# Row statistics wholly on GpSimd, row sums wholly on VectorE, in a graph layer with two layer norms

### What does this kernel compute?

```python
h = relu(layernorm(x))                        # x: 3327 x 512
x = x + (adj @ (h @ W) + bias)                # adj: 3327 x 3327
h = relu(layernorm(x))
x = x + attention_layer(h)                    # = x + h when adj has no element equal to 1
```

### What does the change do?

GpSimd computes the whole chain from mean and variance to the scale and the shift (`scales`): `var_eps`, a new `minus_mean`, `rstd` and `nmr`. VectorE's `shift` goes, in the main loop and in the tail. The factor H_SCALE is folded into the scale of the main loop's tiles (the square of 1/8 times the variance), so the first tile needs no scaled copies and two instructions lose a constant. In the tail GpSimd adds no rows; VectorE adds those of blocks 0, 1 and 2 at the places shown, and makes the sum of the counts ahead of the last block's end. Block 3 still has no shift: VectorE subtracts its mean.

```diff
                 sp.wait_ge(rows_made[b], 1)
                 sp.dma_start(dram["out"][first:first + rows, :], rows_out[0:rows, b, :]).then_inc(stored[b], 16)
 
+        def scales(pool, at, n, batch, square):
+            of = slice(at, at + n)
+            pool.wait_ge(var_done, batch + 1)
+            nc.gpsimd.tensor_scalar(var_eps[:, of], mv[:, of, 1], EPS, square, ALU.add, ALU.mult).then_inc(eps_added, 1)
+            nc.gpsimd.tensor_scalar(minus_mean[:, of], mv[:, of, 0], -1.0, 1.0, ALU.mult, ALU.mult
+                                    ).then_inc(mean_turned, 1)
+            pool.wait_ge(eps_added, batch + 1)
+            nc.gpsimd.tensor_tensor(rstd[:, of], var_eps[:, of], minus_half[:, 0:n], ALU.pow).then_inc(rstd_done, 1)
+            pool.wait_ge(mean_turned, batch + 1)
+            pool.wait_ge(rstd_done, batch + 1)
+            nc.gpsimd.tensor_tensor(nmr[:, of], minus_mean[:, of], rstd[:, of], ALU.mult).then_inc(stat_done, 1)
+
         def pool_tiles(pool):
             def split_weight(k):
                 pool.wait_ge(w_in, 16)
...
             nc.gpsimd.memset(minus_half[:], -0.5).then_inc(half_made, 1)
             pool.wait_ge(half_made, 1)
             for s, (t, n) in enumerate(STEPS):
-                root(pool, t, n, s)
+                scales(pool, t, n, s, H_SCALE ** -2)
                 if 0 <= s - W_STEP < C:
                     split_weight(s - W_STEP)
             pool.wait_ge(bias_in, 16)
...
                 nc.gpsimd.tensor_tensor(x1[:, b, :], x[:, b, :], bias[:], ALU.add).then_inc(bias_added, 1)
 
         def pool_rows(pool):
-            for b in range(len(BLOCKS)):
-                root(pool, T + b, 1, len(STEPS) + b)
-                if b > 0 and b < LAST:
-                    pool.wait_ge(h2_made, b)
-                    nc.gpsimd.tensor_tensor(rows_out[:, b - 1, :], h2[:, b - 1, :], x1[:, b - 1, :], ALU.add
-                                            ).then_inc(rows_made[b - 1], 1)
+            for b in range(LAST):
+                scales(pool, T + b, 1, len(STEPS) + b, 1.0)
+            at = T + LAST
+            pool.wait_ge(var_done, len(STEPS) + len(BLOCKS))
+            nc.gpsimd.tensor_scalar(var_eps[:, at:at + 1], mv[:, at:at + 1, 1], EPS, 1.0, ALU.add, ALU.mult
+                                    ).then_inc(eps_added, 1)
+            pool.wait_ge(eps_added, len(STEPS) + len(BLOCKS))
+            nc.gpsimd.tensor_tensor(rstd[:, at:at + 1], var_eps[:, at:at + 1], minus_half[:, 0:1], ALU.pow
+                                    ).then_inc(rstd_done, 1)
 
         act_counts = [0]
 
...
                 ring_free(t, n)
                 act.wait_ge(h_made, t + n)
                 bank, slot = C + t % H_RING, t % RING
-                nc.scalar.activation(h_hi[:, slot:slot + n, :], psum[:, bank:bank + n, :], ACT.Copy, scale=H_SCALE
+                nc.scalar.activation(h_hi[:, slot:slot + n, :], psum[:, bank:bank + n, :], ACT.Copy
                                      ).then_inc(h_hi_made, 1)
 
             def adj_high(s):
...
             act.wait_ge(constants, 1)
             nc.scalar.activation(sign[:, 0, 0:1], ones[:], ACT.Copy)
             adj_high(0)
-            act.wait_ge(first_scaled, 2)
-            nc.scalar.activation(h_hi[:, 0, :], x[:, 0, :], ACT.Relu, bias=first_shift[:],
-                                 scale=first_scale[:]).then_inc(h_hi_made, 1)
+            act.wait_ge(stat_done, 1)
+            nc.scalar.activation(h_hi[:, 0, :], x[:, 0, :], ACT.Relu, bias=nmr[:, 0:1],
+                                 scale=rstd[:, 0:1]).then_inc(h_hi_made, 1)
             make_h(0)
             for s, (t, n) in enumerate(STEPS):
                 if s > 0:
...
                 nc.scalar.activation(h2[:, b, :], x1[:, b, :], ACT.Relu, bias=nmr[:, T + b:T + b + 1],
                                      scale=rstd[:, T + b:T + b + 1]).then_inc(h2_made, 1)
 
-        def root(pool, at, n, batch):
-            pool.wait_ge(var_done, batch + 1)
-            nc.gpsimd.tensor_scalar(var_eps[:, at:at + n], mv[:, at:at + n, 1], EPS, 1.0, ALU.add, ALU.mult
-                                    ).then_inc(eps_added, 1)
-            pool.wait_ge(eps_added, batch + 1)
-            nc.gpsimd.tensor_tensor(rstd[:, at:at + n], var_eps[:, at:at + n], minus_half[:, 0:n], ALU.pow
-                                    ).then_inc(rstd_done, 1)
-
-        def shift(dve, at, n, batch):
-            dve.wait_ge(rstd_done, batch + 1)
-            nc.vector.scalar_tensor_tensor(out=nmr[:, at:at + n], in0=mv[:, at:at + n, 0], scalar=-1.0,
-                                           in1=rstd[:, at:at + n], op0=ALU.mult, op1=ALU.mult).then_inc(stat_done, 1)
-
         def dve_tiles(dve):
             def x_spread(t):
                 if t == 0:
...
                 bank, slot = C + t % H_RING, t % RING
                 dve.wait_ge(h_hi_made, s + 1)
                 dve.wait_ge(h_made, t + n)
-                nc.vector.scalar_tensor_tensor(out=h_lo[:, slot:slot + n, :], in0=psum[:, bank:bank + n, :],
-                                               scalar=H_SCALE, in1=h_hi[:, slot:slot + n, :], op0=ALU.mult,
-                                               op1=ALU.subtract).then_inc(h_lo_made, 1)
+                nc.vector.tensor_tensor(h_lo[:, slot:slot + n, :], psum[:, bank:bank + n, :],
+                                        h_hi[:, slot:slot + n, :], ALU.subtract).then_inc(h_lo_made, 1)
 
             nc.vector.memset(zeros[:], 0.0).then_inc(zeros_made, 1)
             nc.vector.memset(ones[:], 1.0)
...
 
             x_spread(0)
             x_variances(0)
-            shift(dve, 0, 1, 0)
-            dve.wait_ge(rstd_done, 1)
-            nc.vector.tensor_scalar(first_scale[:], rstd[:, 0:1], H_SCALE, None, ALU.mult).then_inc(first_scaled, 1)
-            dve.wait_ge(stat_done, 1)
-            nc.vector.tensor_scalar(first_shift[:], nmr[:, 0:1], H_SCALE, None, ALU.mult).then_inc(first_scaled, 1)
             spread_steps = 1
             for s in range(len(STEPS)):
                 ahead = range(spread_steps, max(spread_steps, min(len(STEPS), s + LEAD + 1)))
...
                 for q in ahead:
                     x_variances(q)
                 h_low(s)
-                for q in ahead:
-                    shift(dve, *STEPS[q], q)
             for c in range(C):
                 dve.wait_ge(g_hi_made, c + 1)
                 nc.vector.scalar_tensor_tensor(out=g_lo[:, c, :], in0=g_acc[c], scalar=G_SCALE / (ADJ_SCALE * H_SCALE),
...
 
             def spread(b, half=0, cols=slice(0, D)):
                 return nc.vector.bn_stats(bn6[:, T + b, half, :], x1[:, b, cols])
+
+            def add_rows(b):
+                dve.wait_ge(h2_made, b + 1)
+                nc.vector.tensor_tensor(rows_out[:, b, :], h2[:, b, :], x1[:, b, :], ALU.add).then_inc(rows_made[b], 1)
 
             def variance(b, n):
                 parts = bn6[:, T + b, :, :].rearrange("p k n -> p (k n)") if n == 2 else bn6[:, T + b, 0, :]
...
                 add_product(b)
                 linked(spread(b))
                 variance(b, 1)
-                shift(dve, T + b, 1, len(STEPS) + b)
+                if b == 1:
+                    add_rows(0)
 
             dve.wait_ge(product_done, LAST + 1)
             add_product(LAST, 0)
             spread(LAST, 0, HALF_COLS[0])
-            dve.wait_ge(h2_made, LAST)
-            nc.vector.tensor_tensor(rows_out[:, LAST - 1, :], h2[:, LAST - 1, :], x1[:, LAST - 1, :], ALU.add
-                                    ).then_inc(rows_made[LAST - 1], 1)
             dve.wait_ge(product_done, LAST + 2)
             add_product(LAST, 1)
             linked(spread(LAST, 1, HALF_COLS[1]))
             variance(LAST, 2)
+            add_rows(1)
+            dve.wait_ge(act_counted, len(CHUNKS))
+            nc.vector.tensor_reduce(ones_of_row[:], ones_seen[:], AX.X, ALU.add).then_inc(ones_summed, 1)
+            add_rows(2)
             s = T + LAST
             dve.wait_ge(rstd_done, len(STEPS) + len(BLOCKS))
             linked(nc.vector.tensor_scalar(h2[:, LAST, :], x1[:, LAST, :], mv[:, s, 0:1], rstd[:, s:s + 1], ALU.subtract,
                                            ALU.mult))
             nc.vector.scalar_tensor_tensor(out=rows_out[:, LAST, :], in0=h2[:, LAST, :], scalar=0.0, in1=x1[:, LAST, :],
                                            op0=ALU.max, op1=ALU.add).then_inc(rows_made[LAST], 1)
-            dve.wait_ge(act_counted, len(CHUNKS))
-            nc.vector.tensor_reduce(ones_of_row[:], ones_seen[:], AX.X, ALU.add).then_inc(ones_summed, 1)
             dve.wait_ge(ones_total, 1)
             nc.vector.tensor_scalar(flag[0:1, 0:1], flag_acc, float(P * T * R), None, ALU.add).then_inc(flag_made, 1)
 
```

More of the change, by code:

```diff
@@ L130, in own_rows @@
         var_eps = sb("var_eps", [P, SETS], F32)
+        minus_mean = sb("minus_mean", [P, SETS], F32)
         rstd = sb("rstd", [P, SETS], F32)
@@ L133, in own_rows @@
         nmr = sb("nmr", [P, SETS], F32)
```

(4 more changed lines are left out.)

### What did one profiled run look like?

One profiled execution on the slowest core, in us unless ns is written; L12 is line 12 of the kernel. 1 busy time (PEld: TensorE's weight loads), 2 busy tenths in 40 slices (PEclk: granted clock), 3 DMA queues, 4 the chain that ended last, 5 costly groups with the idle time before them and its releaser, 6 DMA issues.

```text
span 92.6 us, 1514 instructions; the slowest of 8 cores (91.8 to 92.6 us)
## 1 busy us (share of the span) xinstructions
PE 72.7 (79%) x390; PEld 37.4 (40%) x390; DVE 66.6 (72%) x129; ACT 62.4 (67%) x88; POOL 37.2 (40%) x61
## 2 busy tenths in 40 slices
PE   1994648593999999999999999999999999900000
PEld 0331224231555555555555454545555444800000
DVE  2325777697999999998989889999135165485843
ACT  2408399499999999999999499975044394570300
POOL 1030522303203031888888881599600002628030
PEclk9999999999999999999999999999999999996555
DMA  0999999999999999999940000000000000030331
GB/s 11 154 220 261 326 282 344 330 345 330 358 313 340 322 361 310 329 333 321 278 61 7 0 4 0 0 7 0 7 4 4 7 4 0 7 117 7 113 113 28
DMA packets 5251, 14.72 MB, mean 159 GB/s; under 512 B 592, under 2 KB 1360, under 8 KB 5104
## 3 DMA queue, kind: packets, MB, share of 16 engines
q1 hardware_dynamic: 5232, 14.52, 50.5%
HBM read 13.66 MB, written 0.85 MB: 157 GB/s over the span
## 4 chain that ended last, share of the span: by engine, by line
issue 24%; POOL 24%; DVE 23%; PE 10%; ACT 7%; DMA 7%; SPq 2%; DVEq 1%; POOLq 1%; ACTq 0%
POOL rstd L331 11%; DVE bn L348 9%; DMA x<-x_own 7%; POOL w_hi L235 4%; POOL var_eps L328 4%; PE psum L458 3%; POOL w_lo L238 3%; PE psum L462 3%; PE psum L459 3%; DVE nmr L336 3%; DVE bn L420 3%; DVE x_own L415 3%; ACT sign L266 2%; POOL w_raw L232 2%; DVE mv L355 2%
## 5 line engine op out<-in xcount | busy, mean ns | idle before, releaser
L458 PE MATMUL psum<-a_hi,h_hi 128*128 128x416 f16 x104 | 35.2, 339 | 4.3 <-DVE a_lo L362 1.6
L459 PE MATMUL psum<-a_lo,h_hi 128*128 128x416 f16 x104 | 35.2, 339 | 0.0
L462 PE MATMUL psum<-a_hi,h_lo 128*128 128x416 f16 x104 | 21.9, 339 | 2.5 <-DVE h_lo L371 2.4
L328 POOL TENSOR_SCALAR var_eps<-mv 128x2 f32<-128x2 f32 (+1 forms) x19 | 3.7, 193 | 46.9 <-DVE mv L355 29.5
L275 ACT ACTIVATE psum<-x,nmr,rstd 128x512 f32<-128x512 f32 x26 | 19.3, 771 | 3.5 <-DVE nmr L336 3.5
L371 DVE SCALAR_TENSOR_TENSOR h_lo<-psum,h_hi 128x1024 f16<-128x1024 f32 (+1 forms) x15 | 16.2, 1082 | 0.7 <-issue 0.7
L348 DVE BATCH_NORM_STATS2 bn<-x 128x6 f32<-128x512 f32 x25 | 16.1, 681 | 0.2 <-DMA x<-x_own 0.2
L458 PEld LDWEIGHTS psum<-a_hi,h_hi 128*128 128x128 f16 x104 | 10.1, 97 | 14.9 <-issue 7.4
L296 ACT ACTIVATE a_hi<-adjT 128x832 f16<-128x832 f32 (+1 forms) x15 | 11.9, 795 | 5.0 <-DMA adjT<-adjT_own 5.0
L462 PEld LDWEIGHTS psum<-a_hi,h_lo 128*128 128x128 f16 x104 | 9.9, 97 | 11.6 <-issue 4.2
L362 DVE SCALAR_TENSOR_TENSOR a_lo<-adjT,a_hi 128x832 f16<-128x832 f32 (+1 forms) x15 | 13.6, 904 | 1.3 <-ACT a_hi L296 1.3
(11 more groups left out here) (37 smaller groups left out, 51.3 us busy)
## 6 DMA issues: line engine op xcount, KB each, us to landing
x<-x_own SPq DMA_DIRECT2D x11, 512.0 KB, 14.8
adjT<-adjT_own SPq DMA_DIRECT2D x11, 416.0 KB, 17.3
w_raw<-w SPq DMA_DIRECT2D x1, 1024.0 KB, 20.3
adjT<-adjT_own SPq DMA_DIRECT2D x4, 208.0 KB, 6.6
x<-x_own SPq DMA_DIRECT2D x3, 256.0 KB, 6.1
out<-rows_out SPq DMA_DIRECT2D x3, 256.0 KB, 2.0
x<-x_own SPq DMA_DIRECT2D x2, 128.0 KB, 2.5
bias<-b SPq DMA_DIRECT2D x1, 256.0 KB, 18.9
```

The source lines that it names most:

```text
L458: nc.tensor.matmul(g_acc[c], hi, a_hi[:, t % RING, :], start=(t == 0), stop=False)
L459: nc.tensor.matmul(g_acc[c], hi, a_lo[:, t % RING, :], start=False, stop=False)
L462: return nc.tensor.matmul(g_acc[c], h_lo[:, t % RING, c * P:(c + 1) * P], a_hi[:, t % RING, :], start=False, stop=(t == T - 1))
```

### What were the times without the change?

| | before |
|---|---|
| device time, median of 3 runs | 94.26 us (94.21 to 94.45) |
| the profiled execution, its own time | 93.83 us |
| its span, slowest core (core 2) | 92.6 us |
| busy, whole span: PE / DVE / ACT / POOL | 72.7 / 66.6 / 62.4 / 37.2 us |
| chain that ended last: issue / POOL / DVE / PE / ACT | 24 / 24 / 23 / 10 / 7% |
| PE busy between 26 and 40 us, between 56 and 71 us | 14.00 of 14, 14.69 of 15 us |
| PE, DVE, ACT and POOL busy in the tail, 81 to 92.6 us | 0.41, 7.01, 2.60, 3.23 of 11.6 us |

### What was expected?

The prediction took VectorE to set the end in the tail and TensorE to starve in the main loop only up to 23 us. It summed 94.26 - 4.1 (tail) - 0.8 (main loop) = 89.4 us, range 88.3 to 90.9.

### What happened to the run time?

Change in run time: -4.4%.

The changed kernel takes 90.12 us (median of 4 runs, 89.57 to 90.83) where the kernel before takes 94.24 us: ratio 0.9562, 95% interval 0.9484 to 0.9641. The profiled execution took 89.57 us, with a span of 88.4 us on its slowest core (core 4). Unaltered, and run again beside the experiments, it took 88.72 us against 93.89 us: ratio 0.946 (0.9432 to 0.9487). The forecast was 89.4 us.

The account below looks back on a forecast made before the run.

Parts of the forecast that it names:

- The tail gives 4.1 us: Tail: with VectorE's new order the last rows are ready at 86.8 instead of 90.9 us, a gain of 4.1 us.
- the pauses between dependent instructions: Tail, VectorE from block 0's variance on: some 1.2 us between dependent instructions, counted in a stretch of 8.5 us.
- All of that goes: Tail: VectorE's last two shifts vanish; the one at 84.37 waited 1.16 us and took 1.14 us during GpSimd's row adds.
- One wait of about 0.9 us is left, in the add of block 0: Tail: VectorE's add waits about 0.9 us, as ScalarE begins h2 only at 78.0, after GpSimd's chain, ending at 78.85.
- The main loop gives 0.8 us: Main loop: without root waits VectorE reaches a_lo of step 4 about 1.5 us sooner; ScalarE gives part back, leaving 0.8 us.
- The lead of 3 us should swallow GpSimd's longer weight steps: Four weight steps: GpSimd's 4.55 us become about 5.0 against TensorE's 4.2; h_hi's some 3 us lead over its matmuls absorbs it.

### Why was the prediction right, and where its steps missed?

The main cause of the measured 4.1 us is the tail. VectorE no longer makes the shift (mean times root) of each block and so no longer waits for GpSimd's root between blocks: the stretch from the first x1 to the last rows fell from 16.46 to 11.76 us on every core. The new tail alone, with the old main loop, made the kernel 4.94 us faster, 89.02 against 93.96 us. The time landed on the forecast partly by luck: the tail gave more than forecast and the main loop less.

**The tail gives 4.1 us.** The mechanism was right and the term too small: it gave 4.70 us. The forecast let the last rows follow the first x1 by 12.4 us; it was 11.76. Successive instructions of VectorE lie closer than forecast: the pauses between dependent instructions, put at 1.2 us, come to about 0.2 us (9.99 us from the end of block 0's variance to the last rows, less 8.5 us of work and waits of 0.80 and 0.52 us). The start of block 1 came 0.10 us after the start of the last statistic of block 0, 0.08 us before that one's end.

**"All of that goes", the wait and the shift stretched by GpSimd's sum.** Right for the time, but the parts aren't equal. With the shift moved and GpSimd still adding two blocks' rows the tail was even shorter, 11.50 us; with only the sums moved to VectorE it was 15.14 us, and the kernel 1.15 us faster instead of 5.2. So the moved shift is the cause, and moving the sums matters only while VectorE has the shift. One rival is small: VectorE also adds block 2 and sums the counts at new places in the last block, which no run changed alone; but up to the last block's first x1 the stretch fell from 11.03 to 6.55 us, and behind it, where those two stand, only from 5.44 to 5.21 us.

The two engines hold each other up in both directions. In the kernel before (core 2) a shift of 0.16 us lasts 1.14 us and ends as GpSimd's sum ends (81.53 and 81.51 us); with the sum made by VectorE the same shift took 0.16 us:

```profile
77.34 0.16 DVE L336 SCALAR_TENSOR_TENSOR nmr<-mv,rstd 128x1 f32<-128x1 f32 x1 [1.16 <-POOL rstd L331]
...
80.25 1.26 POOL L256 TENSOR_TENSOR rows_out<-h_own,x_own 128x512 f32<-128x512 f32 x1
80.39 1.14 DVE L336 SCALAR_TENSOR_TENSOR nmr<-mv,rstd 128x1 f32<-128x1 f32 x1 [1.17 <-POOL rstd L331]
```

In the changed kernel GpSimd's root of the last block took 0.88 us beside VectorE's add, where it took 0.55 before. The Trainium skill (SBUF — State Buffer, SBUF: two separate sides) describes a port pair that the two share as an exclusive lock for the whole instruction, held by VectorE also when it has two SBUF inputs against a GpSimd instruction that reads SBUF; these durations agree with it. An x1 instruction, with one input in PSUM, wasn't held: where GpSimd still added rows, one of 32 x 256 kept its 0.41 us inside GpSimd's sum of 1.26 us.

**One wait of about 0.9 us is left, in the add of block 0.** Right: 0.80 us. A second of 0.52 us was missed, the last block's root behind the adds.

**The main loop gives 0.8 us.** Too large: the new loop with the old tail took 0.36 us off (93.60 against 93.96 us). The mechanism was right as far as TensorE: it starved less early (busy 11.3 us instead of 10.1 between 9 and 24 us), and the products began 0.9 us sooner in the first profile, 2.0 us in the repeat (68.30 against 70.29 us). The step that missed is the one that carried this to the end unreduced. Between the loop and the tail VectorE jumps over the code of the general path, which these inputs don't take. It stood still there for 2.4 us before and 3.2 to 3.7 us after, so that the first x1 started 0.3 us later in the first profile. With the tail's code placed right behind the loop the pause was 1.04 us, the wait for the product, so the rest is the jump; the time gained nothing (89.41 us, against 90.12 and 88.72 us with the jump ahead of the tail). The jump then came behind the rows, where the span ran on for 4.4 us instead of 1.7, and the tail grew from 11.76 to 12.27 us, as x1 of the next two blocks now waited for TensorE's products. The Trainium skill (Runtime: NRT & Kernel Launch, Instruction fetch mechanics) says that a taken branch to code outside the window already fetched waits for a DMA of that code; the run agrees with a cost tied to the jump, and doesn't show the fetch itself. Why the jump costs about 0.9 us more behind the new loop is open: it came with the loop (3.2 to 3.55 us with the old tail) and not with the tail (2.33 to 2.54 us with the old loop), and no run took it apart.

**The lead of 3 us should swallow GpSimd's longer weight steps.** This failed. The weight steps grew as forecast, from 4.55 to between 4.8 and 5.1 us, but TensorE had come nearer by its own gain, ScalarE waited 1.75 us for a shift, and TensorE waited up to 1.5 us in all near the end of the loop. Splitting the weight two steps later took all of these waits away and 1.04 us off the time (87.68 against 88.72 us).

**89.4 us, range 88.3 to 90.9.** Measured 90.12, and 88.72 when repeated: the forecast lies between. The surplus of the tail (0.6 us) and the missing 0.4 us of the loop offset each other, which is luck. Most of the difference between the two profiled executions (89.57 and 88.40 us), 1.1 of 1.2 us, arises by the end of the main loop: GpSimd began on the weight 1.3 us later in the first (37.4 against 36.0 us, medians of the cores), as it waited for its transfer. That the later weight caused the later loop end fits the run with the split moved, but no run set the arrival alone.

### What carries over to other kernels?

When one engine waits in the middle of its own stream for a tiny result of another, give the other the rest of that small chain: the gain here was most of the waits between blocks, over three times what moving the bulk work gave (4.96 against 1.3 us of the tail). Then look at what the freed time runs into: here the transfer of the weight, a job placed ahead of the statistics on the engine that received them, and a jump ahead of the tail. A gain at the end of a loop counts only once the first instruction of the next stage starts sooner.

### What did the runs show of the hardware?

- A jump past a long stretch of code cost VectorE a pause of 2.4 us in one layout and 3.2 to 3.7 us in another, with the product it needs ready 1.1 and 2.6 us (core 2 before, core 4 after) ahead of its end. ScalarE's pause at the same place was 2.0 us in both. Without a jump at that place VectorE waited 1.04 us, for the product.
- VectorE and GpSimd hold each other up even where one instruction is tiny: 0.16 us of VectorE became 1.14 us beside a GpSimd sum of 1.26 us, and 0.19 us of GpSimd became 0.50 us beside a VectorE add of 0.69 us.
- Two measurements of one unaltered kernel, 90.12 and 88.72 us, differed together with the arrival of the weight (37.4 and 36.0 us), while its tail agreed to 0.02 us on all cores.
